# A perceiver block on one core: the low half of a chunk's exponentials ahead of the maximum of a later chunk in VectorE's order

**Trace summary.** How to read it: one execution, slowest core, us unless ns; L and a number is a source line. 1 busy time by engine, 2 the same in 40 slices (tenths; PEclk the granted TensorE clock), 3 DMA queues, 4 the chain that set the end, 5 groups by cost and what they waited for, 6 DMA issues and landing times.

```text
span 1031.9 us, 24245 instructions
## 1 busy us (share of the span) xinstructions
PE 999.0 (97%) x9456; PEld 694.7 (67%) x9456; DVE 886.5 (86%) x1331; ACT 755.2 (73%) x1188; POOL 333.1 (32%) x468
## 2 busy tenths in 40 slices
PE   6889999999999999999999999999999999999988
PEld 4434544667777677777777777777777774858777
DVE  6999888999998999999999999999999953655633
ACT  2133338999997999999999999998888862427632
POOL 4882362232332333334343433333343311100000
PEclk9999999999999999999999999999999999999999
DMA  7654362999999999999999999999999997050000
GB/s 249 217 195 135 107 145 63 201 218 220 212 224 200 210 218 208 216 201 210 210 202 197 225 206 206 202 214 203 211 209 194 218 229 303 1 196 30 2 21 21
DMA packets 587475, 184.32 MB, mean 179 GB/s; under 512 B 569057, under 2 KB 575201, under 8 KB 586721
## 3 DMA queue, kind: packets, MB, share of 16 engines
q1 hardware_dynamic: 587088, 182.25, 84.6%
q10 hardware_dynamic: 272, 0.52, 0.1%
HBM read 39.07 MB, written 1.05 MB: 39 GB/s over the span
## 4 chain that ended last, share of the span: by engine, by line
PE 84%; DVE 6%; DMA 4%; ACT 3%; issue 2%; POOL 1%; POOLq 0%; ACTq 0%; DVEq 0%; SPq 0%
PE ps_o L1402 10%; PE ps_o L1403 10%; PE ps_o L1406 10%; PE ps_s L1383 7%; PE ps_s L1384 7%; PE ps_s L1385 7%; DMA pt_both<-p_both 4%; PE ps_t L1383 3%; PE ps_t L1384 3%; PE ps_t L1385 3%; PE ps_t L1303 2%; PE ps_s L1280 2%; DVE qrot L942 1%; DVE wq_lo L920 1%; PE ps_t L1267 1%
## 5 line engine op out<-in xcount | busy, mean ns | idle before, releaser
L1041 DVE SCALAR_TENSOR_TENSOR p_both<-prob,p_both 128x1024 f16<-128x1024 f32 x256 | 316.0, 1234 | 9.1 <-ACT p_both L703 9.0
L713 ACT ACTIVATE prob<-sized,nrow 128x1024 f32<-128x1024 f32 x256 | 292.0, 1141 | 28.5 <-DVE p_both L1041 20.5
L703 ACT ACTIVATE p_both<-prob 128x1024 f16<-128x1024 f32 x256 | 270.6, 1057 | 25.2 <-DMA pt_both<-p_both 1.8
L1402 PE MATMUL ps_o<-kn,pt_both 128*128 128x128 f16 x2048 | 256.2, 219 | 3.5 <-DMA pt_both<-p_both 3.2
L1403 PE MATMUL ps_o<-kn,pt_both 128*128 128x128 f16 x2048 | 256.1, 219 | 0.0
L1052 DVE TENSOR_SCALAR_CACHE_REDUCE sized<-ps_s,against 128x1024 f32<-128x1024 f32 x170 | 217.6, 1280 | 12.1 <-PE ps_s L1385 11.3
L1402 PEld LDWEIGHTS ps_o<-kn,pt_both 128*128 128x128 f16 x2048 | 200.1, 98 | 38.4 <-DMA pt_both<-p_both 7.8
L1403 PEld LDWEIGHTS ps_o<-kn,pt_both 128*128 128x128 f16 x2048 | 200.4, 98 | 28.2
L576 POOL TENSOR_TENSOR pair_sum<-rsum 128x2 f32<-128x2 f32 x64 | 53.4, 834 | 413.7 <-ACT prob L713 413.7
L1406 PE MATMUL ps_o<-kn,pt_both 128*128 128x128 f16 x2048 | 156.1, 219 | 0.0
L1383 PE MATMUL ps_s<-kt,q_hi 128*128 128x512 f16 x340 | 129.4, 381 | 2.1 <-DVE qcos L952 2.1
(11 more groups left out here) (224 smaller groups left out, 1633.3 us busy)
## 6 DMA issues: line engine op xcount, KB each, us to landing
wgu_raw<-w_gu_dram SPq DMA_DIRECT2D x11, 512.0 KB, 7.6
wq_s<-wq_t_dram SPq DMA_DIRECT2D x16, 256.0 KB, 5.1
wot_s<-wo_t_dram SPq DMA_DIRECT2D x16, 256.0 KB, 2.9
kvr<-ctx_kv_dram SPq DMA_DIRECT2D x8, 512.0 KB, 6.0
pt_both<-p_both SPq DMA_TRANSPOSE x256, 4.1
kvr<-w_mix_dram SPq DMA_DIRECT2D x4, 1024.0 KB, 7.5
wkcq_s<-w_kcq_dram SPq DMA_DIRECT2D x16, 192.0 KB, 3.4
wdn_raw<-w_dn_dram SPq DMA_DIRECT2D x1, 2816.0 KB, 14.0
```

Source lines behind the costliest of these rows:

```text
L703: nc.scalar.mul(p_hi(n), prob[:, n % 2, :], PSCALE).then_inc(hi_done, 1)
L713: nc.scalar.activation(prob[:, n % 2, :], sized[:, n % KEPT, :], ACT.Exp, bias=nrow[:, i, :], scale=-1.0, accum_out=rsum[:, i, c:c + 1]).t ...
L1041: nc.vector.scalar_tensor_tensor(out=p_lo(n), in0=prob[:, n % 2, :], scalar=PSCALE, in1=p_hi(n), op0=ALU.mult, op1=ALU.subtract).then_inc( ...
L1402: nc.tensor.matmul(o, pt_hi[:, k, :], kn[:, b, p, 0, keys], start=(n % NCH + k == 0), stop=False)
```

**Timings so far.**

| what | value |
|---|---|
| three executions | 1026.18, 1027.93 and 1030.13 us, median 1027.93 |
| the profiled execution | 1033.66 us, of them 1031.9 us from its first to its last instruction |
| TensorE clock granted, mean | 0.995 of full speed |
| busy: TensorE / VectorE / ScalarE / GpSimd | 999.0 / 886.5 / 755.2 / 333.1 us |
| lo, line 1041 | 256 instructions, 1234 ns each |
| max, line 1052 | 256 instructions, 1280 ns each |
| exp, line 713, and hi, line 703 | 256 each, 1141 and 1057 ns |

**Task.**

```python
q_r = einsum('bshq,hqr->bhsr', rope(einsum('bshk,hkq->bshq', hidden_q @ Wq.T, w_kc_q)), W_qr)
k_r = einsum('bld,hdr->bhlr', kv_r, W_kr)             # kv_r: the context with rope
attn = softmax(einsum('bhsr,bhlr->bhsl', q_r, k_r), axis=-1)
ctx_c = einsum('bhsl,bld->bhsd', attn, kv_r)          # then w_kc_kv and Wo
```

**Patch.** In VectorE's loop over the chunks `take_lo(n)` moves from behind `look_ahead(n + 5)` and `context_low` to the front. `low_half` and the powers at n = 58, which stood behind take_lo(n), stay where they are and so now stand behind max(n+5) and `context_low`. No instruction is added or taken away, and no semaphore changes.

```diff
             for n in range(FIRST):
                 look_ahead(n)
             for n in range(NCHUNK):
+                take_lo(n)
                 if n + FIRST < NCHUNK:
                     look_ahead(n + FIRST)
                 if n % NCH == 1 and n >= 2 * NCH:
                     context_low(n // NCH - 2)
-                take_lo(n)
                 k = (n - SPLIT_FROM) // SPLIT_EVERY
                 if 0 <= k < SPLITS and (n - SPLIT_FROM) % SPLIT_EVERY == 2:
                     low_half(k)
```

**Predicted.** TensorE was taken to set the pace, 21.08 us for eight chunks, with the loop of 21.71 us becoming the bound after the change. 15.1 less 1.4 of lead gives +13.7 us on 1027.93, so 1041.6 us; range 1034 to 1048.

**Effect.** Change in run time: +1.0%.

The changed kernel took **1038.82 us** (median of four executions, 1038.59 to 1038.95) against 1028.59 us of the kernel before beside it (four, 1026.18 to 1030.13): **1.0101 times as long**, 95% interval 1.0081 to 1.0122, so 10.2 us slower. The profiled execution took 1038.95 us, 1037.1 from its first to its last instruction, and lies on its median, where that of before (1033.66) stands 5.1 above the 1028.59.

The account below looks back on a forecast made before the run.

Parts of the forecast that it names:

- the even tile: Tile with high_half on ScalarE and low_half on VectorE; max(4t+3) to max(4t+7) was forecast at 11.41 us.
- The walk from row to row: Step-by-step sum through VectorE and ScalarE from max(4t+3) to max(4t+7): 21.71 us for two tiles.
- the odd tile: Tile without high_half and low_half, with the old tile's context on ScalarE; max(4t+3) to max(4t+7) forecast at 10.30 us.
- The loop, 24 x 0.63 = 15.1: Path rowmax, exp, hi, lo, max over two tiles, 0.63 us longer than TensorE's 21.08, in 24 pairs; chance 0.75.
- The stop at chunk 54, nothing: Longest wait of lo for hi, 2.7 us; costed at nothing, as already there before and covered by TensorE's lead.
- the 3.0 us of transposes: TensorE's waits for transposes, 200 to 840 us; at most 3.0 us saved, taken as nothing, kept for the range.
- The lead, 1.4: Lead at the start, max(12) to scores(15), 2.6 us; the move takes 1.2, leaving 1.4 to swallow loss.
- The list: VectorE's own steps for two tiles without waits: 20.4 us, leaving some 0.6 us to spare against TensorE's pace.
- TensorE covers it: Rival: steps through ScalarE overlap more, so the path stays under 21.08 us; not slower, 1027.9 us; chance 0.09.
- earlier transposes win: Rival: earlier lo's remove TensorE's 3.0 us of waits and no wait replaces them; 1024.9 us; chance 0.04.
- GpSimd holds lo: Rival: a 0.40 us GpSimd step holds lo(4t+3), 12 us over 48 tiles, 6 if half; about 1048 us; chance 0.12.

Follow-up runs that it names:

- experiment 3: The changed kernel with ScalarE's high_half one turn later, behind hi(4t+1) instead of hi(4t): 1028.34 us, ratio 0.9989 to the kernel before.
- run 6: The kernel before with an extra ScalarE copy behind high_half once per pair of tiles, 24 in all: 1031.83 us, ratio 1.0027.

**Why the prediction was right, and where its sizes were off.**

**The mechanism was right.** The result, 1038.82, lies in the range, 2.8 us under the forecast of 1041.6, and slower is where the chances stood. exp(4t) is released by rowmax, lo waits for hi, and the even tile is the long one. The walk from row to row, counted from the start of max(4t+3), against the even tile of the timeline above:

| step | walked | measured |
|---|---|---|
| exp(4t) starts | 1.59 | 532.74 - 531.23 = 1.51 |
| max(4t+5) | 5.15 | 5.07 |
| hi(4t+1) ends | 7.02 | 6.96 |
| lo(4t+1) | 7.05 | 6.99 |
| low_half | 9.67 | 9.59 |
| max(4t+7) | 11.41 | 11.33 |

It is off by the same 0.08 nearly all along, and most of that arises at one step: I let exp start 0.10 behind rowmax, because it had started 0.10 behind lo; behind rowmax it starts 0.04 later (532.54 + 0.16 = 532.70 to 532.74). With 0.09 less in the odd tile as well the pair takes 21.54 instead of 21.71.

**The sizes, term by term.**

- *The loop, 24 x 0.63 = 15.1.* In steady state it is 21.55 - 21.08 = 0.47 a pair; 17 pairs from max(64) on lost 7.9. In the five pairs up to max(48) it was nearer 0.8, 3.9 in all: ScalarE also takes a size in each tile there (0.61 us), which my walk left out, and in the even tile exp starts behind ScalarE's own list (rowmax(6) ends at 227.17, exp(24) starts at 227.61, 0.44 later instead of 0.04). Those 22 lost 11.9; by my term they would have lost 13.9.
- *The stop at chunk 54, nothing.* This step failed: I argued that the stop is there before too and that the lead covers the max behind it. The two pairs that hold the stop lost 3.9, more than the 1.3 that the loop would have taken in them. The lead was gone by then (TensorE waits for a maximum from 282.7 us on), and there was no spare time to win it back. The stop itself had shrunk, because ScalarE no longer ran so far ahead of TensorE, whose sums it waits for there: it sat 0.9 us at it instead of 4.2, and lo(55) waited 0.46 instead of 2.73. These are the two lo(55), before and after (timelines of DVE):

```profile
318.10 1.23 DVE L1041 SCALAR_TENSOR_TENSOR p_both<-prob,p_both 128x1024 f16<-128x1024 f32 x1 [2.73 <-ACT p_both L703]
...
315.69 1.23 DVE L1041 SCALAR_TENSOR_TENSOR p_both<-prob,p_both 128x1024 f16<-128x1024 f32 x1 [0.46 <-ACT p_both L703]
```

What my sum never named are the powers at n = 58, eight small instructions that hold VectorE from 327.38 to 328.80, 1.4 us, right in front of max(64). Loop and stop together are 15.8 instead of 15.1; that their errors cancel is luck.

- *What before already loses, nothing.* I had the 3.0 us of transposes as a bound and took 0. The kernel before itself runs 2.3 us over TensorE's pace up to max(200), what is left of its stop, and this isn't paid on top: 15.8 - 2.3 = 13.5. With loop and stop nearly cancelling, this is the largest error that remains in the sum.
- *The lead, 1.4.* From 13.5 lost by VectorE to 11.2 lost by TensorE are 2.3; I had 1.4. This is a difference of milestones. Read as I had read it, the lead left was 1.1: max(12) ends at 185.66 and scores(15) start at 186.76.

13.7 was predicted, 11.2 is what the profiles show for the loop over the chunks, 10.2 the medians.

One reading was off without touching the forecast: rowmax takes 0.20 of VectorE's list and not 0.29, since the lo behind it starts 0.07 after it (568.25 to 568.32). The list is 20.3 us, and the spare time 0.8.

**What should have shown it.** The waits of lo for hi: 24.2 us over the whole execution, 30 forecast, 9.0 on the page before (18.5 against 6.7 from 200 to 840 us). max to max: 21.55, not 21.7. Two expectations were wrong. I wanted TensorE to wait 10 to 16 us for max and hardly for transposes; its matmuls waited 3.8 and 5.0, its weight loads 7.1 and 14.8. A lo that is late makes its transpose late, so the same delay reaches TensorE through two doors, and the profile books it at the one that opens last. Nor does the sum tell the loss: 8.8 us of matmul waits are only 5.8 more than the 3.0 before, about half of the 11.2 between the milestones. And I wrote that behind chunk 200 eight maxima take 21.08, and that nothing is won back. VectorE runs at 10.2 us a tile there (765.21 to 775.43 in its timeline) until it has its lead again; TensorE doesn't gain by that, which is what matters.

**The rivals.** *TensorE covers it* and *earlier transposes win*: refuted, the step over eight chunks is 21.55. The Trainium skill, Perfetto Trace Analysis, section Identifying the Most-Contended Engine, has the engine with the highest occupancy optimized first, and judges TensorE not by its matmul time but by the arithmetic it does and its weight loads. Taken by the weight loads, VectorE leads in both kernels (97.59 against 73.21 before, 95.19 against 71.00 after); but experiment 3 got the time back on ScalarE (89.52) with VectorE's list untouched, so here the ranking didn't tell what bounds. *GpSimd holds lo*: as the cause of this loss it falls, since no lo of the changed kernel takes more than 1.25 us (1.22 is the usual), and a held lo would not explain why moving low_half takes the loss away. The holding itself is real, though, and I had read it wrong (last section).

**What to carry to other kernels.**

Before you move a step on an engine that looks nearly full, walk the chain of dependencies that closes over one tile, with the steps from start to start of the profile, and compare its length with the pace of the busiest engine: a loop through two engines can be the bound while neither is full. In such a loop, work that stands behind the wait costs its full length, and the same work put into the wait costs nothing; so place the helpers first and count the look-ahead second. And take the loss between milestones inside the loop: two single profiles differed here by half of it.

**What the runs showed that was not expected.**

- A helper of 0.60 us, moved by one turn, is worth the whole loss: 1038.82 us with it behind the wait, 1027.24 and 1026.36 with it inside, once in each of 24 pairs.
- How long after its release an instruction starts differs: exp 0.04 us behind rowmax and 0.10 behind lo, lo 0.03 behind hi (538.19 to 538.22).
- GpSimd and lo do hold each other up. The timelines of the dosed kernel before (run 6), first of POOL:

```profile
524.56 1.17 POOL L577 TENSOR_TENSOR pair_sum<-rsum 128x2 f32<-128x2 f32 x1 [5.61 <-ACT prob L714]
...
526.70 0.40 POOL L562 TENSOR_TENSOR q_raw<-arena,power 128x128 f32<-128x128 f32 x1
...
537.81 0.40 POOL L562 TENSOR_TENSOR q_raw<-arena,power 128x128 f32<-128x128 f32 x1
```

and of DVE:

```profile
524.47 1.22 DVE L1043 SCALAR_TENSOR_TENSOR p_both<-prob,p_both 128x1024 f16<-128x1024 f32 x1
...
526.91 1.27 DVE L1043 SCALAR_TENSOR_TENSOR p_both<-prob,p_both 128x1024 f16<-128x1024 f32 x1
...
537.91 1.38 DVE L1043 SCALAR_TENSOR_TENSOR p_both<-prob,p_both 128x1024 f16<-128x1024 f32 x1
```

The pair_sum that starts 0.09 us behind a lo ends at 525.73, 0.04 after that lo (525.69). So it is throughout the kernel before: 48 of the 64 pair_sums start while a lo runs and end 0.05 us after it, 0.31 to 1.27 us long; the other 16 take 0.19. The other way round, a lo that starts with 0.19 us of GpSimd's step left is 0.05 longer, and one with 0.30 left is 0.16 longer: 0.11 more left, 0.11 longer. The kernel before bears this out over all its 256 lo's: 25 start with 0.19 left and are 0.05 to 0.06 longer, 19 start with 0.30 to 0.32 left and are 0.16 to 0.18 longer, and no other is, 4.4 us in all. In the changed kernel the step has 0.11 or 0.12 left at nearly every lo that meets it, and none is held by more than 0.02; this is where the fall from 1234 to 1221 ns comes from. Both read as one of the two standing still until the other is done, the lo counted from some 0.14 us after its start. The Trainium skill, SBUF - State Buffer, section Who interferes with whom, says just that of a VectorE instruction with two SBUF inputs beside a GpSimd step that reads SBUF: the one that issues second fully blocks. In the prediction I took the 0.05 of the earlier trace rows as evidence against the block; with the second pair it is evidence for it. It cost the kernel before these 4.4 us on VectorE and 3.8 us of exp waiting for a pair_sum (200 to 840 us), on two engines that had time to spare behind TensorE's pace. That contention makes these durations is inferred from their agreement; no run took GpSimd's steps away.
